# Weighting gathered v on three engines: four heads move to GpSimd, one stays on VectorE, three on ScalarE

## The edit

GpSimd multiplies heads 1 to 4 of a step's v by their weights, in one operation of 128 x 520 ahead of that step's pair of gathers; VectorE keeps head 0, ScalarE heads 5 to 7. TensorE waits for the third share too. The ring goes from 8 lanes of 7 units to 10 lanes of 6, with one gather semaphore for each lane; a gather's waits are made once for the two gathers of a step, and the k part of a lane is kept for five steps where it was four. The two copies out of PSUM in the batch's chain (the row ends, 1 x 240, and the carries, 128 x 2) go from VectorE to ScalarE, which makes them between its weighting and its sums. The first and last stages have the same operations.

```diff
--- before.py
+++ after.py
@@ -27,10 +27,10 @@
 SLOTS = 4
 AHEAD = SLOTS - 1
 PARTS = 3
-LANES, UNITS = 8, 7
+LANES, UNITS = 10, 6
 KEEP_K = LANES // 2
 KEEP_V = LANES * (UNITS - 2) // 2
-GS = 2 * LANES
+GS = LANES
 
 INV, FM, LM, SEG = 0, P, 2 * P, 3 * P
 LOC0 = 3 * P + P + 2
@@ -41,7 +41,7 @@
 EPS = 1e-5
 SCALE = DK ** -0.5
 SUM_DVE = 4
-W_DVE, W_POOL = 4, 0
+W_DVE, W_POOL = 1, 4
 NQ = 8
 
 assert STEPS % G == 0 and ROWS <= P
@@ -563,13 +563,13 @@
                 bound = pool.to_reg(BLOCKS * P - 1)
 
                 def gathers(s):
+                    b = s // G
+                    if s % G == 0:
+                        wait(pool, s_idx[b % 3], 16 * (b // 3 + 1))
+                    wait(pool, s_redd, s - KEEP_K + 1)
+                    wait(pool, s_reda, s - KEEP_K + 1)
+                    wait(pool, s_pv, s - KEEP_V + 1)
                     for n in (2 * s, 2 * s + 1):
-                        b = n // J
-                        if n % J == 0:
-                            wait(pool, s_idx[b % 3], 16 * (b // 3 + 1))
-                        wait(pool, s_redd, s - KEEP_K + 1)
-                        wait(pool, s_reda, s - KEEP_K + 1)
-                        wait(pool, s_pv, s - KEEP_V + 1)
                         pool.indirect_dma_start(out=row_at(n), out_offset=None, in_=kv_tab,
                                                 in_offset=bass.IndirectOffsetOnAxis(ap=idx[:, b % 3, n % J:n % J + 1], axis=0),
                                                 bounds_check=bound, oob_is_err=False).then_inc(s_g[n % GS], 16)
@@ -584,6 +584,14 @@
                 for s in range(LEAD):
                     gathers(s)
                 for it in range(STEPS + LAG):
+                    u = it - LAG
+                    if u >= 0:
+                        j = 2 * u % J
+                        wait(pool, s_wts, u // G + 1)
+                        wait(pool, s_oht, u + 1)
+                        vp = v_at(u)[:, :, W_DVE:W_DVE + W_POOL, :]
+                        wp = wts[:, u // G % 2, :].rearrange("p (h j) -> p j h", h=HEADS)[:, j:j + 2, W_DVE:W_DVE + W_POOL]
+                        nc.gpsimd.tensor_tensor(vp, vp, wp.unsqueeze(3).to_broadcast([P, 2, W_POOL, DZ]), ALU.mult).then_inc(s_wp, 1)
                     b = stage(it, 2)
                     if b is not None:
                         open_node(b)
@@ -648,6 +656,7 @@
                     if u >= 0:
                         wait(pe, s_oht, u + 1)
                         wait(pe, s_wd, u + 1)
+                        wait(pe, s_wp, u + 1)
                         wait(pe, s_wa, u + 1)
                         wait(pe, s_acc, u)
                         vv = v_at(u)
@@ -679,6 +688,20 @@
                                 ins = nc.scalar.activation(vv[:, i, h, :], vv[:, i, h, :], ACT.Copy,
                                                            scale=wts[:, u // G % 2, h * J + j + i:h * J + j + i + 1])
                         ins.then_inc(s_wa, 1)
+                    d = stage(it, 1)
+                    if d is not None:
+                        wait(act, s_endT, d + 1)
+                        wait(act, s_carry, 2 * d)
+                        wait(act, s_cin, d)
+                        nc.scalar.activation(datarow[0:1, 1:2 * ROWS + 1].rearrange("a (n w) -> a n w", n=2)
+                                             .rearrange("a n (h j) -> a n h j", h=HEADS)[:, :, :, 0:J - 1],
+                                             ps_w[0:1, 0:2 * P].rearrange("a (n w) -> a n w", n=2)[:, :, 0:ROWS]
+                                             .rearrange("a n (h j) -> a n h j", h=HEADS)[:, :, :, 0:J - 1], ACT.Copy).then_inc(s_dat, 1)
+                    d = stage(it, 2)
+                    if d is not None:
+                        wait(act, s_cc, d + 1)
+                        wait(act, s_df, d)
+                        nc.scalar.activation(cs[0:ROWS, :], ps_m[0:ROWS, cc_at:cc_at + 2], ACT.Copy).then_inc(s_cs, 1)
                     if s < STEPS:
                         j = 2 * s % J
                         wait(act, s_mul, s + 1)
@@ -692,6 +715,7 @@
                     if b is not None:
                         wait(act, s_wT, b + 1)
                         wait(act, s_wd, G * (b - 1))
+                        wait(act, s_wp, G * (b - 1))
                         wait(act, s_wa, G * (b - 1))
                         nc.scalar.activation(wts[:, b % 2, :], ps_w[:, wt_at:wt_at + ROWS], ACT.Copy).then_inc(s_wts, 1)
 
@@ -731,12 +755,6 @@
                     v.tensor_tensor_scan(Gm[0:ROWS, ::-1], m[:, SEG + P:SEG - 1:-1], Fm[0:ROWS, ::-1], -BIG, ALU.add, ALU.max).then_inc(s_ends, 1)
 
                 def row_scans(b):
-                    wait(dve, s_endT, b + 1)
-                    wait(dve, s_carry, 2 * b)
-                    v.tensor_copy(datarow[0:1, 1:2 * ROWS + 1].rearrange("a (n w) -> a n w", n=2)
-                                  .rearrange("a n (h j) -> a n h j", h=HEADS)[:, :, :, 0:J - 1],
-                                  ps_w[0:1, 0:2 * P].rearrange("a (n w) -> a n w", n=2)[:, :, 0:ROWS]
-                                  .rearrange("a n (h j) -> a n h j", h=HEADS)[:, :, :, 0:J - 1]).then_inc(s_dat, 1)
                     wait(dve, s_dat, b + 1)
                     wait(dve, s_cin, b)
                     wait(dve, s_cc, b)
@@ -750,7 +768,6 @@
                 def maxima(b):
                     m = masks[0:ROWS, b % 2]
                     wait(dve, s_cc, b + 1)
-                    v.tensor_copy(cs[0:ROWS, :], ps_m[0:ROWS, cc_at:cc_at + 2]).then_inc(s_cs, 1)
                     v.scalar_tensor_tensor(datarow[0:1, 0:ROWS].rearrange("a (h j) -> a h j", h=HEADS)[:, :, 0:1], carry[0:1, 0, :, J - 1:J],
                                            resrow[0:1, b % 2, 1, 0, J - 2:J - 1],
                                            ps_w[0:1, 0:ROWS].rearrange("a (h j) -> a h j", h=HEADS)[:, :, J - 1:J],
```

## What the kernel has to compute

```python
q = (h @ Wq).reshape(n, H, DK)
k = (h @ Wk).reshape(n, H, DK)
v = (h @ Wv).reshape(n, H, DK)
e = jnp.einsum('ehd,ehd->eh', k[src], q[dst]) / np.sqrt(DK).astype(np.float32)
m = jax.ops.segment_max(e, dst, num_segments=n)
ex = jnp.exp(e - m[dst])
z = jax.ops.segment_sum(ex, dst, num_segments=n)
attn = ex / z[dst]
a = jax.ops.segment_sum(attn[:, :, None] * v[src], dst, num_segments=n)
a = a.reshape(n, DM)
o = a @ Wo
x = _layernorm(h + o, ln1_g, ln1_b)
f = jax.nn.relu(x @ W1 + b1) @ W2 + b2
return _layernorm(x + f, ln2_g, ln2_b)
```

## The kernel as it stood

| | before |
|---|---|
| median of 3 runs | 2827.57 us (2821.05 to 2828.13) |
| profiled execution, its span | 2821.73 us, 2819.5 us |
| TensorE busy | 2466.1 us (87%) |
| VectorE busy | 2304.0 us (82%) |
| ScalarE busy | 2023.0 us (72%) |
| GpSimd busy | 1229.8 us (44%) |

### Its profile

One profiled execution on the slowest core, in us unless ns is written; L12 is line 12 of the kernel. 1 busy time (PEld: TensorE's weight loads), 2 busy tenths in 40 slices (PEclk: granted clock), 3 DMA queues, 4 the chain that ended last, 5 costly groups with the idle time before them and its releaser, 6 DMA issues. The chain is left out here.

```text
span 2819.5 us, 52645 instructions
## 1 busy us (share of the span) xinstructions
PE 2466.1 (87%) x9682; PEld 1424.9 (51%) x9682; DVE 2304.0 (82%) x4426; ACT 2023.0 (72%) x11321; POOL 1229.8 (44%) x1211
## 2 busy tenths in 40 slices
PE   9999999688888888888878888888888885999997
PEld 3444444245555555555545555555555554555554
DVE  5113222399999999999989999999999995899997
ACT  1111111399999999899989999999999985444443
POOL 2001000355554555455544555555545540556565
PEclk9999999899999999999999999999999999999998
DMA  4444332588887888788878888888878871344433
GB/s 171 155 116 165 116 118 112 203 290 273 275 271 252 275 281 273 250 271 273 276 243 254 279 272 268 263 270 272 277 251 273 270 256 55 116 127 124 129 120 93
DMA packets 250170, 608.22 MB, mean 216 GB/s; under 512 B 56179, under 2 KB 92147, under 8 KB 249758
## 3 DMA queue, kind: packets, MB, share of 16 engines
q0 software_dynamic: 130960, 435.20, 46.4%
q1 hardware_dynamic: 117774, 167.97, 20.3%
q10 hardware_dynamic: 1152, 2.10, 0.2%
HBM read 735.92 MB, written 176.96 MB: 324 GB/s over the span
## 5 line engine op out<-in xcount | busy, mean ns | idle before, releaser
L573 POOL DMA_INDIRECT ring<-kv_tab,idx x880 | 900.9, 1024 | 861.9 <-PE ps_a L656 604.6
L656 PE MATMUL ps_a<-ring,oht 128*128 128x260 f32 x3520 | 880.4, 393 | 198.2 <-DVE R L785 115.0
L690 ACT ACTIVATE ring<-ring 128x64 f32<-128x64 f32 x3520 | 843.6, 243 | 84.3 <-DVE ring L712 76.5
L679 ACT ACTIVATE ring<-ring,wts 128x65 f32<-128x65 f32 x3520 | 884.8, 337 | 0.0
L656 PEld LDWEIGHTS ps_a<-ring,oht 128*128 128x128 f32 x3520 | 640.4, 191 | 463.0 <-issue 381.8
L607 PE MATMUL ps_qx<-qr,oh 128*128 x2640 | 657.5, 386 | 108.7 <-DVE oh L791 60.4
L690 ACT ACTIVATION_READ_ACCUMULATOR ring<-ring 128x1 f32 x3520 | 665.0, 189 | 0.0
L712 DVE TENSOR_TENSOR ring<-ps_qx,ring 128x1024 f32<-128x1024 f32 x440 | 535.9, 1218 | 37.5 <-PE ps_qx L607 21.2
L607 PEld LDWEIGHTS ps_qx<-qr,oh 128*128 128x128 bf16 x2640 | 256.3, 100 | 381.4 <-issue 159.2
L785 DVE SCALAR_TENSOR_TENSOR R<-R,keep_t,ps_a 128x520 f32 x440 | 329.1, 748 | 38.2 <-issue 17.3
L799 DVE TENSOR_TENSOR ring<-ring,wts 128x520 f32<-128x520 f32 x440 | 302.0, 686 | 0.0
(11 more groups left out here) (149 smaller groups left out, 2388.6 us busy)
## 6 DMA issues: line engine op xcount, KB each, us to landing
qr<-q_d SPq DMA_DIRECT2D x440, 384.0 KB
a_d<-R SPq DMA_DIRECT2D x440, 260.0 KB
locb<-loc_d SPq DMA_DIRECT2D x220, 128.0 KB
kv_tab<-ring SPq DMA_DIRECT2D x49, 516.0 KB, 2.7
ring<-in_x SPq DMA_DIRECT2D x98, 256.0 KB, 2.7
q_d<-ring POOLq DMA_DIRECT2D x49, 384.0 KB, 2.6
ring<-kv_tab,idx POOLq DMA_INDIRECT x880, 5.6
ring<-a_d SPq DMA_DIRECT2D x49, 260.0 KB, 3.5
```

The costliest lines, as they stand in the source:

```text
L573: pool.indirect_dma_start(out=row_at(n), out_offset=None, in_=kv_tab, in_offset=bass.IndirectOffsetOnAxis(ap=idx[:, b % 3, n % J:n % J + 1 ...
L656: ins = nc.tensor.matmul(ps_a[:, n, 0:W // 2], oht[:, u % 2, i, :], vv[:, i, 4 * n:4 * n + 4, :].rearrange("p h d -> p (h d)"), start=(i = ...
L679: ins = nc.scalar.activation(vv[:, i, h, :], vv[:, i, h, :], ACT.Copy, scale=wts[:, u // G % 2, h * J + j + i:h * J + j + i + 1])
L690: ins = nc.scalar.activation(prod, prod, ACT.Copy, accum_out=est[:, s // G % 2, h, j + i:j + i + 1])
```

## Forecast, written ahead of the run

VectorE and ScalarE bound the edge stage at 4.12 us a step; GpSimd would then set 3.8, plus 0.05 for handovers. 0.27 us less times 440 gave about 115 us, rounded to 105: 2722 us, 2640 to 2830 with 8 in 10.

## On the chip

New time over old: 0.972, so faster.

| | before | after |
|---|---|---|
| median | 2827.85 us (2821.05 to 2829.14, 4 runs) | 2745.77 us (2742.63 to 2755.36, 4 runs) |
| profiled execution's span | 2819.5 us | 2740.8 us |
| TensorE waits for q blocks in the edge stage | 44.9 us, 17 times | 87.5 us, 33 times |

The ratio is 0.972, with a 95% interval of 0.969 to 0.975: 82 us less. The edge stage, from the first to the last product of q and k (the line that writes `k_at`), went from 535.6 to 2331.5 us to 534.1 to 2254.0 us, 76 us of it.

A forecast was written before the change was run, and what follows sets the result against it.

The forecast's parts named there:

- VectorE and ScalarE set the pace together: Edge stage before the change: busy 385.5 and 379.1 us in 400 us, so nearly everything taken from both lies on the path.
- the weighting that VectorE would lose: Edge stage: VectorE's weighting falls from 0.69 to an estimated 0.26 us a step with 130 columns for 520, 0.43 us less.
- The copies: Two batch copies leaving VectorE for ScalarE, 0.385 and 0.137 us a batch: 0.07 us a step off VectorE, about 0.07 onto ScalarE.
- handovers and a slower one-hot on VectorE: Edge stage: two more handovers between engines for the batch's copies, and VectorE's one-hot perhaps held up; 0.05 us counted.
- 0.27 us times 440 steps: Edge stage gain: 4.12 - 3.85 = 0.27 us a step, times 440, given as about 115 us less.
- GpSimd becomes the fullest engine: Edge stage: gathers and a 1.29 us multiply take 3.33 us, with one-hot and gaps 3.8 us a step, just above the others.
- Stalls that do not shrink: Reason for rounding the gain of about 115 us down to 105 us.
- The way to the slower side: Slower outcome, chance 0.17: at 4.3 us a step, 80 us more, about 2905 us, by either of two mechanisms.
- GpSimd and VectorE stretching each other: Slower case: GpSimd's multiply and gathers and VectorE's operations stretch each other through shared access to the ring's memory.
- TensorE getting its heads late: Slower case: TensorE, now waiting for GpSimd at every step, hands its sum late.

## Review

### Why the prediction was right, and where its steps were not

**The main cause.** The change took 82 us off (2827.9 to 2745.8 us) because it relieved VectorE and ScalarE, which set the pace: VectorE's weighting fell from 0.69 to 0.28 us a step and ScalarE's from 2.01 to 1.53, and the quickest batches of eight steps went from 32.15 to between 29.2 and 29.4 us. About half of that relief was given back, mostly to transfers that now land too late. And it is a gain only because the ring keeps k for five steps: with that constant at four and all else as in the change, the kernel took 2909.2 us, slower than before.

**Direction and sum.** Forecast were 2722 us and a range of 2640 to 2830; 2745.8 lies inside, and the gain of 82 us is four fifths of the 105 forecast. That VectorE and ScalarE set the pace together held, and so did the weighting that VectorE would lose: 0.43 us a step estimated, 0.41 measured. The copies were counted at 0.07 us a step, 29 us over the stage; with them back on VectorE the kernel took 2754.0 us, 8 us more with overlapping intervals. Of the 0.05 us a step counted for handovers and a slower one-hot on VectorE, the one-hot alone took 0.04: it went from 0.350 to 0.429 us, every second step. One product is off: 0.27 us times 440 steps is 119 us and not 115.

**"GpSimd becomes the fullest engine" and sets 3.8 us a step: not borne out.** Its round of multiply and two gathers takes 3.59 us in the timeline (1501.49 to 1505.08 us), as its multiply lasts 1.07 us and not 1.29. That is about as long as VectorE's work (365.2 us of 400, or 3.61 us a step of 3.95), and less work on GpSimd did not help: with three of its four heads left out the kernel took 2783.0 us, not less, and with q blocks loaded early 2732.3 us against 2681.1. Only the quickest batch got shorter, 29.42 to 29.02 us. Fuller than all of them was SyncE, which issues the transfers and which the prediction left out: its program takes 29.8 us a batch of eight steps, 3.73 us a step, before any wait, and with q blocks loaded early the typical batch was 30.06 us. That SyncE sets this pace is read from these numbers; no run shortened its program. That the predicted 3.85 us a step came near the measured 3.95 was luck in part: 3.95 is the pace of engines at 3.6 to 3.7 us a step plus the stalls below.

**"Stalls that do not shrink": a term of 10 us that was mis-sized.** They grew. Waits for q went from 44.9 to 87.5 us, waits of VectorE's one-hot for `locb` from 5.5 to 41.2 us, and TensorE's time at the lower clock of 1.2 GHz, into which it fell behind such waits, from 23.8 to 71.4 us. Where TensorE had to wait for a block of q, the block let it go on 6.4 to 6.6 us after the request at the median, before and after. From a request to the moment when TensorE was ready for the block there were 6.0 us at the median before the change, 4.4 after it, and 7.5 after it with the request moved one step ahead; that kernel took 2681.1 us, 65 us less, and the kernel before gained 35 us by the same move. The worst requests are those behind the masks: one was made at 1107.53 us, when SyncE, busy with masks until 1104.42 us, had not waited for anything, and TensorE was ready for the block 0.96 us later and got it at 1114.28. Issuing the masks holds SyncE 5.3 us a batch (this is the timeline of the changed kernel with q early):

```profile
1094.58 0.43 SPq L201 DMA_DIRECT2D locb<-loc_d  x1
1095.13 3.89 SPq L206 DMA_DIRECT2D masks<-row_d  x8
1099.06 1.37 SPq L208 DMA_DIRECT2D resrow<-res_d  x2
1102.16 0.11 SPq L555 DMA_DIRECT2D a_d<-R  x1
...
1106.31 0.36 SPq L201 DMA_DIRECT2D locb<-loc_d  x1
```

Between the two `locb` requests lie 11.7 us, and later ones come 6 us apart. This fits with the first step of a batch being the slow one (5.6 us on average after, 5.0 before); moving the masks or shortening SyncE's program was not tried.

**The ring was left out of the sum, and it decides the sign.** The prediction priced no part of it. By itself it does nothing: the old kernel with ten lanes took 2824.4 us (ratio 0.9998). The new split without it took 2917.9 us. When a gather waits for the newest sums (with k kept for four steps in over half of the steps it starts within 0.8 us behind ScalarE's last one), GpSimd's multiply stands behind that wait and two gathers, and TensorE's scatter product behind the multiply. One step of slack opens this: the gather then starts 2.5 us behind that sum at the median.

**The way to the slower side was real.** The prediction named two mechanisms, GpSimd and VectorE stretching each other and TensorE getting its heads late, with 2905 us. The split without the longer ring shows both at 2917.9 us, and the change with k kept for four steps at 2909.2 us: there an operation of 128 x 8 took 1.16 us for 0.22, and TensorE's scatter product waited for the multiply. What the prediction did not see is that the ring's one step more decides between this case and the gain. How much each mechanism costs was not parted by a run. In the change as it is, the multiply mostly falls on VectorE's product and add, each with an input in PSUM, and these keep their 1.21 and 0.75 us. The Trainium skill, in "SBUF — State Buffer", section "Who interferes with whom", says that a VectorE instruction with two SBUF inputs contends with a GpSimd instruction that reads the SBUF, and that one with at most one, outside VectorE's two-port modes, does not; these traces agree, with 1.430 us for 0.330 and 0.750 for 0.747.

### What to carry to other kernels

When work moves to an engine that also feeds the pipeline, look at what its next wait stands in front of: one more step of buffering was worth 163 us here, and nothing before the work was moved. Before shortening a step, hold the time from each transfer's request to its use against its time to land: here 4.4 us stood against some 6.5. Count the program of the engine that issues the transfers like any other engine's: 29.8 us a batch of SyncE lay just under the 30.8 us that the batch came down to, though SyncE moves no data itself. And place an engine's new operation against what runs beside it: the same multiply cost VectorE nothing over operations with a PSUM input and up to 1.1 us over small ones with both inputs in the SBUF.

### What the runs showed of the hardware that was not expected

- GpSimd's multiply of 128 x 520 with a broadcast weight took 1.07 us and the 128 x 512 ones of the finishing stage 1.27 us; 128 x 130 took 0.40 us. From 130 to 520 columns that is 1.7 ns a column.
- In the collisions it was VectorE that waited: its record starts 0.12 us before the multiply's (1508.69 and 1508.81 us) and ends 0.04 us after it, while the multiply keeps its 1.07 us. The Trainium skill, in "SBUF — State Buffer", section "Who interferes with whom", has the order of issue decide which of the two engines blocks; by the starts of these records VectorE came first and still waited. Whether a record's start is the time of issue was not tested.
- TensorE's clock fell to its lower level behind waits for late transfers (17 stretches, 71.4 us after the change): q's expansion then took 2.74 us for 1.46 and the scatter product 3.44 for 1.99.
- SyncE, with no arithmetic at all, needs 29.8 to 30.3 us a batch for its own program; two loads of a step's description into registers take 0.71 and 0.73 us a step of it.
- Less work on GpSimd cost 37 and 51 us; longer waits for q and `locb` and more time at the lower clock (112.2 us for 71.4, and 61.2 for 3.4) came with it, and why the transfers came later is open.
